# Node-feature gathers of two graph convolutions by edge tile instead of by step, and one-hot masks built tile by tile

### What is the reference?

```python
# L1: edge network with batch norm over all edges
z = concatenate([x[dst], x[src], edge_features], axis=1)
signal = softplus(batchnorm(z @ W_core.T + b_core))
gate = sigmoid(batchnorm(z @ W_filter.T + b_filter))
x = x + segment_sum(gate * signal, dst)
...
# L3: two convolutions
def gcn_conv(x, src, dst, W, b, n):
    deg = segment_sum(ones, dst, n)
    dinv = where(deg > 0, rsqrt(maximum(deg, 1.0)), 0.0)
    h = x @ W
    msg = h[src] * (dinv[src] * dinv[dst])[:, None]
    return segment_sum(msg, dst, n) + b
h = relu(gcn_conv(x, src, dst, W1, b1, n))
x = gcn_conv(h, src, dst, W2, b2, n)
```

### What was edited?

In both convolutions the gathers go by edge tile: 196 groups of 8 instead of 208, into a ring of 16 groups (128 tiles) that lies in the buffer of the table just stored. A row table gives, for each step, the place of its edge tile in the ring; TensorE loads it beside the place in PSUM. A step can lie up to 97 tiles ahead of its edge tile's number, so a gather group h may start once 3 groups fewer than h + 1 are summed (it was 4). The last 12 groups of steps wait for no gather. The one-hots of the second layer and of the convolutions come from eight tensor_scalar operations, each with one destination per partition, in place of one tensor_tensor over 8 tiles. Lines that assert sizes are left out.

```diff
--- before.py
+++ after.py
...
 T8 = TT * RING * G
 HT = T8 + G
 TREG = 1700
+LONG = 16
+LT = T8 // (G * LONG)
+LREST = T8 // G - LT * LONG
+AHEAD = LONG - (W + G - 2) // G
 TPOS = P * 195 * 10
 WPC = 7
 CHUNKS = W // WPC
...
 ZEROS = 195
 BIG = 2.0 ** 100
 EPS = 1e-5
...
 
 
 
...
         deg = sb("deg", [P, W])
 
         aux_flat = aux[:, :, :].rearrange("p a b -> p (a b)")
+        tab_flat = tab[:, :, :].rearrange("p a b -> p (a b)")
         ob = aux_flat[:, 0:G * P].bitcast(BF16).rearrange("p (b u f) -> p b u f", b=2, u=G)
 
-        def split_rows(buf, k):
-            return buf[:, k, :, :].rearrange("p u f -> p (u f)").bitcast(BF16)[:, 0:G * D3].rearrange("p (u f) -> p u f", f=D3)
-
-        g_rows = [split_rows(buf_b, k) for k in range(2)] + [split_rows(buf_c, k) for k in range(2)]
+        g_ring = tab_flat.bitcast(BF16)[:, 0:LONG * G * D3]
+        g_rows = [g_ring[:, k * G * D3:(k + 1) * G * D3].rearrange("p (u f) -> p u f", f=D3) for k in range(LONG)]
+        g_places = aux_flat[0:1, 0:2 * S].bitcast(I32)
         g_hot = buf_a[:, 0, :, :].rearrange("p u f -> p (u f)").bitcast(BF16).rearrange("p (b u f) -> p b u f", b=2, u=G)
         g_sum = [buf_d[:, k, :, 0:D] for k in range(2)]
         att_ring = aux_flat[:, 2 * G * P:2 * G * P + RING * G * D2].rearrange("p (q u f) -> p q u f", q=RING, u=G)
...
         y_buf = tab[:, 0:4 * G, :].rearrange("p (q u) f -> p q u f", q=4)
         z_buf = tab[:, 4 * G:8 * G, :].rearrange("p (q u) f -> p q (u f)", q=4)
         log_buf = buf_b[:, :, :, :].rearrange("p b u f -> p b (u f)")
-        tab_flat = tab[:, :, :].rearrange("p a b -> p (a b)")
         hot2 = tab[:, 8 * G:10 * G, :].rearrange("p (b u) f -> p b u f", b=2)
         lb_hot = [buf_a[:, 0, :, :], buf_a[:, 1, :, :], hot2[:, 0, :, :], hot2[:, 1, :, :]]
         lb_rows = [buf_c[:, k, :, 0:D1] for k in range(2)]
...
         e_in = [s.edges_in0, s.edges_in1, s.edges_in2, s.edges_in3]
         rows_in = [s.rows_in0, s.rows_in1, s.rows_in2, s.rows_in3]
 
-        TURNS_BEFORE = (0, TURNS, TURNS + TT, 2 * TURNS + TT)
+        TURNS_BEFORE = (0, TURNS, TURNS + TT, TURNS + 2 * TT)
 
         def rows_landed(engine, i, q, stage):
             engine.wait_ge(rows_in[q], i * (G * 16) + (TURNS_BEFORE[stage] + 1) * (G * 16))
...
                 skip_runtime_bounds_check_because="the table's entries are clamped to it")
             return v
 
-        def load_pairs(engine, table, g):
-            why = "the table's entries are differences inside a group of steps"
+        def load_pairs(engine, table, g, top, top_at):
+            why = "the table's entries are made from clamped step places"
             _, v = nc.values_load_multi_w_load_instructions(
-                table[:, bass.ds(g * 2 * G, 2 * G)], engines=(engine,), min_val=0, max_val=(G - 1) * P,
+                table[:, bass.ds(g * 2 * G, 2 * G)], engines=(engine,), min_val=0, max_val=max(top, top_at),
                 skip_runtime_bounds_check_because=why)
-            return v[0:G], [nc.s_assert_within(a, 0, (G - 1) * D2, skip_runtime_bounds_check_because=why) for a in v[G:2 * G]]
+            return [[nc.s_assert_within(a, 0, t, skip_runtime_bounds_check_because=why) for a in part] for part, t in ((v[0:G], top), (v[G:2 * G], top_at))]
 
         def load1(engine, table, g, top):
             _, v = nc.values_load_multi_w_load_instructions(
...
         def one_hot(engine, to, g):
             return engine.tensor_tensor(to, bc(iota[:, :].unsqueeze(1), [P, G, P]),
                                         bc(step_slice(dst_s, g).unsqueeze(2), [P, G, P]), ALU.is_equal)
+
+        def one_hot_by_step(engine, to, g):
+            for u in range(G):
+                last = engine.tensor_scalar(to[:, u, :], iota[:, :], step_col(dst_s, g, u), None, ALU.is_equal)
+            return last
 
         def window(t, w, n, start=0):
             return t[:, bass.ds(w, 1), start:start + n].rearrange("p a b -> p (a b)")
...
             for b in range(TB):
                 pool.indirect_dma_start(weight_t[:, b, :], None, weight_tab.rearrange("p (b e) -> (p b) e", e=P),
                                         bass.IndirectOffsetOnAxis(ap=last_i[:, b:b + 1], axis=0)).then_inc(s.weights_in, 16)
-            pool.wait_ge(s.gcn_stored, 32)
-            gathers(gcn_tab[0], g_rows, s.g0_indices, s.g0_rows_used)
-            pool.wait_ge(s.gcn_stored, 64)
-            gathers(gcn_tab[1], g_rows, s.g1_indices, s.g1_rows_used)
+            def tile_gathers(table, h, k, idx_ready, free):
+                pool.wait_ge(idx_ready, h + 1)
+                pool.sem_inc(s.passed, 1)
+                pool.wait_ge(free, h + 1)
+                pool.sem_inc(s.passed, 1)
+                for u in range(G):
+                    pool.indirect_dma_start(g_rows[k][:, u, :], None, table[:, :],
+                                            bass.IndirectOffsetOnAxis(ap=idx[:, k % RING, u:u + 1], axis=0)).then_inc(rows_in[k % RING], 16)
+
+            for conv, (idx_ready, free) in enumerate(((s.g0_indices, s.g0_rows_used), (s.g1_indices, s.g1_rows_used))):
+                pool.wait_ge(s.gcn_stored, 32 * conv + 32)
+                with pool.Fori(0, LT) as i:
+                    for k in range(LONG):
+                        tile_gathers(gcn_tab[conv], i * LONG + k, k, idx_ready, free)
+                for k in range(LREST):
+                    tile_gathers(gcn_tab[conv], LT * LONG + k, k, idx_ready, free)
 
 
         @block.scalar
...
 
             split_parts(0)
             act.wait_ge(s.l2_indices, RING * (TT + 1))
-            indices(s.g0_indices)
-            with act.Fori(0, TURNS) as i:
+            indices(s.g0_indices, gate_s)
+            with act.Fori(0, TT) as i:
                 for q in range(RING):
-                    next_indices(i, q, s.g0_indices, 2)
+                    next_indices(i, q, s.g0_indices, 2, gate_s)
             act.wait_ge(s.node_in, 6)
             node_copies(3 * CHUNKS, tab_d)
             split_parts(1)
-            act.wait_ge(s.g0_indices, RING * (TURNS + 1))
-            indices(s.g1_indices)
-            with act.Fori(0, TURNS) as i:
+            act.wait_ge(s.g0_indices, RING * (TT + 1))
+            indices(s.g1_indices, gate_s)
+            with act.Fori(0, TT) as i:
                 for q in range(RING):
-                    next_indices(i, q, s.g1_indices, 3)
+                    next_indices(i, q, s.g1_indices, 3, gate_s)
             act.wait_ge(s.node_in, 7)
             node_copies(4 * CHUNKS, tab_d)
             std(5)
...
                 return last
 
             def aggregate(left_ready, conv, free, done):
-                with pe.Fori(0, TURNS) as i:
+                def group(i, q, landed):
+                    g = i * RING + q
+                    pe.wait_ge(left_ready, g + 1)
+                    if landed:
+                        rows_landed(pe, i, q, conv)
+                    pe.wait_ge(free, g + 1)
+                    for c in range(4):
+                        pe.matmul(ps[:, 4 * (q % 2) + c, :].rearrange("p (k f) -> p k f", f=P), zero_b[:, :],
+                                  bc(ident_b[:, :].unsqueeze(1), [P, 4, P]), start=True, stop=False, skip_group_check=True)
+                    rel, at = load_pairs(mybir.EngineType.PE, g_places, g, (G - 1) * 2 * P, (LONG * G - 1) * D3)
+                    for u in range(G):
+                        last = pe.matmul(ps_flat[:, bass.ds(rel[u] + 4 * (q % 2) * 512, D3)], g_hot[:, q % 2, u, :], g_ring[:, bass.ds(at[u], D3)],
+                                         start=False, stop=True, skip_group_check=True)
+                    last.then_inc(done, 1)
+
+                with pe.Fori(0, TT) as i:
                     for q in range(RING):
-                        g = i * RING + q
-                        pe.wait_ge(left_ready, g + 1)
-                        rows_landed(pe, i, q, conv)
-                        pe.wait_ge(free, g + 1)
-                        for c in range(4):
-                            pe.matmul(ps[:, 4 * (q % 2) + c, :].rearrange("p (k f) -> p k f", f=P), zero_b[:, :],
-                                      bc(ident_b[:, :].unsqueeze(1), [P, 4, P]), start=True, stop=False, skip_group_check=True)
-                        rel = load8(mybir.EngineType.PE, rel2_s, g, (G - 1) * 2 * P)
-                        for u in range(G):
-                            last = pe.matmul(ps_flat[:, bass.ds(rel[u] + 4 * (q % 2) * 512, D3)], g_hot[:, q % 2, u, :], g_rows[q][:, u, :],
-                                             start=False, stop=True, skip_group_check=True)
-                        last.then_inc(done, 1)
+                        group(i, q, True)
+                with pe.Fori(TT, TURNS) as i:
+                    for q in range(RING):
+                        group(i, q, False)
 
 
             def lb_turn(g, q, turn, age):
...
                     for c in range(2):
```

(20 more changed lines are left out.)

### What did one profiled run look like?

The page is one execution under the profiler, slowest core; times in us unless marked ns, Lnnn a source line. Parts: engine busy times, 40 slices in busy tenths (PEclk is TensorE's granted clock), DMA queues, the critical chain, the costliest instruction groups (busy, mean ns, idle before and its releaser), DMA issues.

```text
span 14476.2 us, 154976 instructions
## 1 busy us (share of the span) xinstructions
PE 6654.4 (46%) x40537; PEld 5719.6 (40%) x40538; DVE 6253.1 (43%) x8876; ACT 1962.9 (14%) x3291; POOL 9264.0 (64%) x8350
## 2 busy tenths in 40 slices
PE   4777878784555555688500000383323333332333
PEld 3777777774545555677400000372111112111112
DVE  4444444444555555799500000596333333333333
ACT  0111111111222222566300000000000001000000
POOL 1888888884777777200377777304777775777775
PEclk7666666666777777899755555796555555555556
DMA  4333333332444444333122222231111111111111
GB/s 90 18 18 18 18 18 18 18 18 59 119 122 120 121 122 121 106 100 99 51 54 54 54 54 54 69 97 50 38 38 38 38 38 41 38 38 38 38 38 34
DMA packets 857709, 836.91 MB, mean 58 GB/s; under 512 B 633277, under 2 KB 639651, under 8 KB 855092
## 3 DMA queue, kind: packets, MB, share of 16 engines
q0 software_dynamic: 456208, 396.61, 18.4%
q1 hardware_dynamic: 401470, 439.92, 9.7%
HBM read 580.76 MB, written 255.06 MB: 58 GB/s over the span
## 4 chain that ended last, share of the span: by engine, by line
POOL 53%; issue 22%; PE 10%; DMA 8%; DVE 4%; SPq 1%; DVEq 1%; POOLq 1%; ACT 0%; ACTq 0%
POOL buf_b L694 17%; POOL buf_c L694 11%; POOL aux L694 10%; POOL lane_tab L677 9%; DMA lane_tab<-rows,idx 8%; POOL acc_w L694 6%; PE ps L1057 3%; PE ps L1161 1%; PE ps L1097 1%; PE ps L1083 1%; PE ps L947 1%; DVE buf_b L1604 1%; PE ps L937 1%; POOL t_first_tab L705 1%; PE ps L1053 1%
## 5 line engine op out<-in xcount | busy, mean ns | idle before, releaser
L677 POOL DMA_INDIRECT lane_tab<-rows,idx x1664 | 2594.4, 1559 | 798.2 <-issue 796.4
L694 POOL DMA_INDIRECT buf_b<-gcn_tab,idx x1664 | 1655.5, 995 | 1291.1 <-issue 1289.3
L1069 PE MATMUL ps<-ident_b,zero_b 128*128 128x512 bf16 x1664 | 778.0, 622 | 3161.3 <-issue 2227.2
L694 POOL DMA_INDIRECT buf_c<-gcn_tab,idx x1664 | 1656.7, 996 | 507.0 <-issue 504.5
L1675 DVE TENSOR_REDUCE buf_d<-ps 128x512 f32<-128x1536 f32 x416 | 731.1, 1758 | 2756.1 <-PE ps L1073 2756.1
L694 POOL DMA_INDIRECT aux<-att_tab,idx x1568 | 1486.6, 948 | 477.6 <-issue 477.6
L1069 PEld LDWEIGHTS ps<-ident_b,zero_b 128*128 128x128 bf16 x1664 | 180.0, 127 | 3532.6 <-issue 2561.7
L694 POOL DMA_INDIRECT buf_b<-src_tab,idx x832 | 869.2, 1045 | 457.8 <-issue 240.9
L694 POOL DMA_INDIRECT acc_w<-src_tab,idx x832 | 879.5, 1057 | 253.5 <-issue 253.5
L971 PE MATMUL ps<-ident,srcg 128*128 128x128 f32 x3328 | 721.4, 404 | 656.9 <-DVE srcg L1312 656.9
L971 PEld LDWEIGHTS ps<-ident,srcg 128*128 128x128 f32 x3328 | 668.4, 307 | 705.8 <-DVE srcg L1312 705.7
(11 more groups left out here) (293 smaller groups left out, 15370.4 us busy)
## 6 DMA issues: line engine op xcount, KB each, us to landing
y_stash<-buf_c SPq DMA_DIRECT2D x208, 512.0 KB, 2.8
tab<-y_stash SPq DMA_DIRECT2D x208, 512.0 KB, 3.3
aux<-in_edge_attr_dram SPq DMA_DIRECT2D x1696, 32.0 KB
h_stash<-aux SPq DMA_DIRECT2D x196, 264.0 KB, 2.1
buf_c<-h_stash SPq DMA_DIRECT2D x156, 264.0 KB, 2.7
lane_tab<-rows,idx POOLq DMA_INDIRECT x1664, 3.2
buf_b<-gcn_tab,idx POOLq DMA_INDIRECT x1664
buf_c<-gcn_tab,idx POOLq DMA_INDIRECT x1664
```

What stands on the lines that cost most here:

```text
L677: pool.indirect_dma_start(lane_tab[k][:, :], bass.IndirectOffsetOnAxis(ap=idx[:, b, u:u + 1], axis=0), rows[:, b, u, 0:D1], None, compute_ ...
L694: pool.indirect_dma_start(to[q][:, u, :], None, table[:, :], bass.IndirectOffsetOnAxis(ap=idx[:, q, u:u + 1], axis=0)).then_inc(rows_in[q] ...
L1069: pe.matmul(ps[:, 4 * (q % 2) + c, :].rearrange("p (k f) -> p k f", f=P), zero_b[:, :], bc(ident_b[:, :].unsqueeze(1), [P, 4, P]), start=T ...
```

### How long did it take before?

| | |
|---|---|
| time, median of 3 runs | 14465.98 us (14465.57 to 14470.51) |
| the profiled execution: its own time, span | 14478.02 us, 14476.2 us |
| granted TensorE clock, mean | 0.654 |
| busy: PE, DVE, ACT, POOL | 46%, 43%, 14%, 64% |
| POOL gathers from gcn_tab, into buf_b and buf_c | x3328, 995 and 996 ns each |
| POOL gathers from src_tab, into buf_b and acc_w | x1664, 1045 and 1057 ns each |
| PE L1069, clearing matmul | x1664, 622 ns each |
| PE L1073, product with the gathered rows | x3328, 364 ns each |
| DVE L1675, joining the three parts | x416, 1758 ns each |
| DVE L1679, adding a group | x416, 693 ns each |
| DVE L439, one-hots of a group, in the convolutions | x418, 1219 ns recorded each |
| chain that ended last | POOL 53%, issue 22%, PE 10%, DMA 8%, DVE 4% |

### What was predicted before the run?

GpSimd's gathers were taken to bound the convolutions and the second layer; 248 us from two convolutions plus 85 from the second layer less 12 of added work is 321 us saved, giving 14145 us, range 14080 to 14240.

### Did it help?

Faster: a run takes 2.4% less time than it did.

| | before | after |
|---|---|---|
| time, median of 4 runs | 14466.97 us (14465.57 to 14470.51) | 14129.42 us (14123.15 to 14134.40) |
| span of the profiled execution | 14476.2 us | 14128.6 us |
| mean granted TensorE clock | 0.654 | 0.663 |

The ratio is 0.9764, with a 95% interval of 0.9752 to 0.9776: 2.36% faster, 337.6 us.

What follows compares the result with a forecast made beforehand.

Steps and rivals of the forecast that it cites:

- What is left of the holds: Convolutions: nearly all 83 us of collisions between gathers and tensor_tensor one-hots go; 8 us left in each.
- The strongest way to a slower kernel: Short bf16 operations hold GpSimd back 1 us in each of 624 groups, about 14,730 us; chance of slower 0.03.
- The count: Each convolution: 1568 gathers instead of 1664, at 1.248 us each 1957 us, 120 less.
- the 12 groups without a gather: End of each convolution: they ran hidden before, now come after the last gather; six pairs give back 76 us.
- A pair: Convolution's end: one-hot 2.1 us, two groups of matmuls 3.9 each, join and add 2.7; about 12.6 us.
- 12 of other time: Each convolution: what the 83 us of collisions leave of the 95 us beyond the gathers' 2077 us.
- a rising clock: End of each convolution: the six pairs perhaps take 60 us instead of 76 if the clock rises.
- The second layer: Gather-bound; 104 collisions cost 105 us; 85 counted as saved, since the one-hot pair grows from 2.4 to 4.3 us.
- The added arithmetic: Row table for the convolutions: the added table arithmetic and copies cost some 12 us.

### Why was the prediction right?

The forecast was 14145 us within 14080 to 14240; the measured time is 14129.4 us, 337.6 us less than before where 321 were forecast. Both gains that it counted on came, with nearly the sizes given; several smaller terms were off, most of them to the cautious side.

**The main cause.** GpSimd making descriptors sets the pace of both convolutions and of the second layer, one gather in 1.248 us (0.95 and a gap of 0.30), and the change takes delays and gathers off it. The larger part is delays. In the kernel before, one gather in each pair of groups lay under the tensor_tensor that makes the one-hots. With the one-hots changed alone, and the same gathers as before, the kernel took 14250.7 us beside 14486.8 for the kernel before on the same chip, 236 us less; with the gathers by edge tile alone it took 14377.0 us, 110 us less; the two ratios multiply to that of the whole change. In the first convolution of the changed kernel, 75.5 us of holds and 119.8 us of gathers are gone and 64.2 us at the end are new, which makes the 131.1 us by which it got shorter; the second convolution gave 128.7 us and the second layer 90.6.

**How the delay is read from a timeline.** In the kernel before, here are rows of one-hots on VectorE in the second layer and in the first convolution, and the gather that the latter holds (start us, us):

```profile
4515.49 2.38 DVE L439 TENSOR_TENSOR aux<-iota,dst_s 128x1024 bf16<-128x1024 f32 x2
...
11517.86 2.36 DVE L439 TENSOR_TENSOR buf_a<-iota,dst_s 128x1024 bf16<-128x1024 f32 x2
11518.15 1.76 POOL L694 DMA_INDIRECT buf_b<-gcn_tab,idx  x1 [0.30 <-issue]
```

A free gather takes 0.94 us. The second layer's gather that started at 4516.73 took 1.96 us: it ended at 4518.69, which is 0.82 us after the pair of tensor_tensors (4517.87). The convolution's ended at 11519.91; the first of the two tensor_tensors had ended near 11519.08 (1.22 us after its start), again 0.83 us earlier. So it looks as if a gather needed something in its first 0.12 us that the VectorE operation has, waited for that operation's end, and did the rest undisturbed. A VectorE operation of the same length that reads PSUM and one SBUF tensor doesn't do this: in the kernel before, of the 92 gathers that started inside such an operation from 4000 to 5000 us, 60 of them 0.1 to 1.1 us into it, none lost more than 0.02 us.

```profile
4522.53 1.23 DVE L1415 TENSOR_TENSOR buf_c<-ps,buf_b 128x1024 f32<-128x1024 f32 x1 [4.66 <-SPq L556]
...
4522.75 0.94 POOL L694 DMA_INDIRECT buf_b<-src_tab,idx  x1 [0.30 <-issue]
```

With one tensor_scalar over 1024 columns in place of the eight short ones, which leaves out seven of eight one-hots, gathers were held until its end again, by up to 0.5 us, and a convolution's gathers took 36 us more than free ones; that kernel took 14174.8 us, beside the same 14486.8 and some 14145 for the changed kernel there (an estimate, 0.9764 of 14486.8). So the change gains by both of its sides, one tensor read in place of two and short operations in place of a long one, which the prediction did not tell apart.

The Trainium skill ("SBUF — State Buffer", section "Who interferes with whom") states that VectorE with two SBUF inputs contends with a GpSimd instruction that reads SBUF, and that tensor_scalar can contend too when it runs in a mode that uses two ports; the traces agree, with holds of 0.8 to 1.0 us from the tensor_tensor, up to 0.5 us from a 1024-column tensor_scalar at the quicker rate, and none from the operation that reads PSUM. The section also tells of a probe in which tensor_tensor did not stall a DMA; the indirect DMAs here were stalled by it, and the measurement decides. The page has the other side wait for the whole instruction; with eight short tensor_tensors in place of the tensor_scalars it waited longer here, for a row of them.

**What is left of the holds.** The prediction took them to go but for 8 us a convolution, from the one place where a row of eight tensor_scalars already ran beside GpSimd, a scatter of 1.59 us beside 1.54; that row wrote float32, and that the new one, writing bf16, would act alike was assumed, and held. In a convolution 86.4 us of excess became 10.9: the short tensor_scalars still cost 0.1 us at times, as in this row and gather of the changed kernel.

```profile
10992.79 3.22 DVE L447 TENSOR_SCALAR buf_a<-iota,dst_s 128x128 bf16<-128x128 f32 x16
...
10994.39 1.06 POOL L728 DMA_INDIRECT tab<-gcn_tab,idx  x1 [0.31 <-issue]
```

The strongest way to a slower kernel was that the short operations, writing bf16, hold GpSimd by 1 us a group; that did not come. It comes near, though, with the other operation: eight tensor_tensors of 128 columns instead, in an otherwise unchanged kernel, held 29 gathers by 1.6 us in 1000 us of a convolution, and the kernel took 14324.4 us, beside the same 14486.8 and 14145.

**The count.** 96 fewer gathers a convolution were put at 120 us by 1.248 us each, and 1664 - 1568 free gathers are 119.8 us. The prediction gave back 76 us for the 12 groups without a gather; the stretch behind the last gather went from 8.3 to 72.5 us, 64 more. A pair was put at 12.6 us and took 10.4: the first group's one-hots take 1.7 us and not 2.1, and a group's clearing and products 3.0 us from one group to the next and not 3.9. The higher clock explains little of this. The granted clock was 0.66 in this stretch and 0.56 from 11000 to 11800 us, where gathers run, both means over times at 1.2 and at 2.4 GHz; but in the kernel before, at a granted clock of 0.50 (1.2 GHz), a group already took only 3.2 us:

```profile
11522.72 1.89 PE L1069 MATMUL ps<-ident_b,zero_b 128*128 128x512 bf16 x4 [7.62 <-DMA buf_b<-gcn_tab,idx]
11524.39 1.49 PE L1073 MATMUL ps<-buf_b,buf_a 128*128 128x192 bf16 x8
```

A convolution was forecast at 2048 us and took 2041. The 2048 is not the sum of its own terms either: 1957 of gathers, 12 of other time, 8 of holds and 76 at the end are 2053 us, 5 more; with the 60 us at the end that the prediction allowed for a rising clock they would be 2037.

**The second layer.** Forecast 85 us, measured 90.6, of 105 that the one-hots' holds cost. The pair of groups stayed bound by the gathers although the one-hots on VectorE's loop grew from 2.4 us, to about 3.3 and not to the 4.3 of the forecast. Another tensor_tensor of this layer, the one that masks the padded edges (acc_w<-buf_c,valid_s), reads two SBUF tensors too and still holds gathers: 33 us in the stretch from 4000 to 5000 us before, 37 after, which is why its gathers stay at 980 and 1014 ns.

**The added arithmetic.** Put at 12 us. The four operations on the row table take 1.05 us each with their gaps, and the stretch from the attention layer's final scaling to the first store grew by just that, from 84.4 to 88.6 us; the copies of the places run while the table is stored, and the first gather starts 10.3 us after the store's start, as before. This term was too large by two thirds.

**What the ring did.** Nothing for the time by itself: in the kernel before, no gap between two gathers of a convolution was longer than 0.31 us, the usual one, so GpSimd never waited for a free place; and with the one-hots alone, in the old ring of 4 groups, the gathers were at 954 and 953 ns. It is needed so that one gathered tile can serve two steps up to 97 tiles apart.

### What carries over to other kernels?

Where GpSimd issues indirect DMAs back to back and sets the pace, compare their mean with a stretch in which VectorE is idle; the excess, here 48 ns on each of 3328 gathers, is time of the whole kernel. Look at which VectorE operation runs when a delayed one starts, and let it read at most one tensor from SBUF in short pieces, even if VectorE then works longer, as long as VectorE isn't the bound. When a gather serves more than one step, the gain is the gathers left out less the steps that now run behind the last one, at their own serial pace: here 120 less 64 us.

### What did the runs show of the hardware that was not expected?

- A row of 16 tensor_tensors of 0.2 us each, two SBUF inputs, held a gather for 1.6 us, until the row's end, when it started 1.60 to 1.62 us into the row (122 of 123 gathers over both convolutions), but seldom when it started 1.40 to 1.48 us into it (4 of 65). In 1000 us of the first convolution the gathers that started at the row's beginning lost at most 0.13 us, and in 1000 us of the second layer, where gathers start at other points of the row, such rows cost 0.7 us in all.
- A gather that was already under way when a row of long tensor_tensors began lost nothing by it (21 such gathers in the first convolution of the kernel before, none slower than 0.95 us).
- One tensor_scalar over 1024 float32 columns with bf16 output took 0.75 us, the tensor_tensor over as many 1.22 us, and the quicker one also held gathers, until its end. The Trainium skill ("VectorE: DVE Perf Modes", section "What auto-detection actually checks") has a two-port mode for one SBUF source and an SBUF destination whose outer dimensions are both even or equal, and both the shorter time and the holds agree with it.
